# A recommendation tower on one core: the side work of a chunk dealt out over other slices, and its G and z2 moved one step earlier

### Which function is being tuned?

```python
def _cin_layer(X0, Xi, W, b):
    H = W.shape[0]
    Wr = W.reshape(H, X0.shape[1], Xi.shape[1])
    return jnp.einsum('hjk,bjd,bkd->bhd', Wr, X0, Xi) + b[None, :, None]
e = jnp.stack([tbl_0[ids[:, 0]], ..., tbl_38[ids[:, 38]]], axis=1)     # (1024, 39, 16)
Xi = X0 = e
for W, b in Ws:                                                       # 3 layers, H = 128
    Xi = _cin_layer(X0, Xi, W, b)
    res.append(Xi.sum(axis=2))
h = jnp.concatenate([z, dense_ctx], axis=1)                           # 384 + 16
h = jnp.maximum(h @ W_top1 + b_top1, 0.0)                             # 512
h = jnp.maximum(h @ W_top2 + b_top2, 0.0)                             # 256
y = h @ W_top3
```

### Which lines change?

All side work gets places by slice and group. G of a chunk now runs from slice 2 to slice 7 of the following step, and its z2 in slices 8 to 13 of that same step, no longer one step later; the dense transpose and half of the MLP's first layer follow in slices 13 and 15, and the rest of the MLP in slices 0 to 2 of the next. X0's transposes are at slices 6, 6, 9 and 10. VectorE makes X1's low half at the end of slice 6 (and still in 15), and the two sums of z0 in slice 0 and slice 8; the sum of the two is taken on GpSimd, and its bias goes into the bias of the MLP once, in the setup. First-layer matmuls in slice 0 come later in the slice, and the gathers and GpSimd's blocks follow the new places. Cut to its core:

```diff
-    TWO_AT = (6, 9)
-    Z2_SLICES, Z2_FROM, Z2_AT_ONCE = (0, 1, 2), 4, 2
-    DENSE_SLICE = 2
-    H1_SLICE, H1_AT = 3, (6, 7, 8, 9)
-    H2_SLICE = 4
-    Y_SLICE, Y_AT = 5, 7
-    COPY_SLICE, CUR_FROM, MOVE_SLICE = 2, 4, 5
-    X0T_SLICES = (6, 7)
-    G_FIRST = 8
+    COPY_AT, CUR_FROM, MOVE_AT = (2, 2), 4, (5, 2)
+    X0T_AT, X0T_OUT_AT, X0T_BANK = ((6, 0), (6, 2), (9, 9), (10, 9)), ((6, 3), (6, 5), (10, 3), (11, 3)), (0, 1, 1, 1)
+    FIRST_REP_AT = (6, 6)
+    G_AT = ((2, 7), (3, 1), (3, 4), (3, 7), (4, 1), (4, 4), (4, 7), (5, 1), (5, 4), (5, 7), (6, 5), (6, 7), (6, 9),
+            (7, 1), (7, 3), (7, 5))
+    G_OUT_AT = [(d, g + 3) if g < 7 else (d + 1, g - 7) for d, g in G_AT]
+    G_BEFORE_X0T = sum(at < X0T_AT[0] for at in G_AT)
+    Z2_PLACES = ([(8, g) for g in range(10) for _ in range(2 if g in (4, 6) else 1)]
+                 + [(d, g) for d in range(9, 14) for g in ((0, 1, 2, 7, 8) if d > 10 else (0, 1, 2, 6, 7, 8))])
+    Z2_OUT_AT = (14, 3)
+    DENSE_AT, DENSE_OUT_AT = (13, 9), (14, 3)
+    H1_AT, H1_LATER = ((15, 5), (15, 8), (0, 1), (0, 4)), 2
+    H1_OUT_AT = (1, 1)
+    H2_AT, H2_OUT_AT = ((1, 7), (1, 9)), (2, 2)
+    Y_AT, Y_OUT_AT = (2, 5), (2, 8)
+    assert len(Z2_PLACES) == FIELDS
...
-    L0_AT = [(1, 2) if d == D - 1 else (3, 5) for d in range(D)]
+    L0_AT = [(7, 9) if d == 0 else (1, 2) if d == D - 1 else (3, 5) for d in range(D)]
 
     X1_HI_AT = {1: (6, 7), 0: (15, 4)}
-    X1_LO_AT = {1: (7, 1), 0: (15, 6)}
-    Z0_AT = {1: (7, 7), 0: (15, 8)}
-
-    MID, MOVE_MID, HI_MID, G_EARLY = 3, 2, 7, 8
+    X1_LO_AT = {1: (6, 9), 0: (15, 6)}
+    Z0_AT = {0: (0, 4), 1: (8, 4)}
+    Z0_ADD_SLICE = 9
+
+    HI_AT = 7
     MADE_MID, LO_MID = 1, 7
-    BLOCK_FIRST, BLOCK_SLOTS = 7, 4
-
-    GATHERS = (3, 3, 3, 3, 3, 0, 6, 5, 1, 1, 2, 2, 1, 2, 1, 3)
+    BLOCK_SLOTS = 4
+
+    GATHERS = (4, 3, 2, 2, 2, 0, 7, 8, 2, 1, 2, 1, 2, 1, 1, 1)
     INDEX_SLICE = 6
     LATE = sum(GATHERS[:INDEX_SLICE])
...
-                if mlp:
-                    after(sp, dense_ps, c - 2)
-                    sp.dma_start(dense_raw[:, :], dense_ctx[bass.ds((c - 2) * P, P), :]).then_inc(dense_in, 16)
+                if previous:
+                    after(sp, dense_ps, c - 1)
+                    sp.dma_start(dense_raw[:, :], dense_ctx[bass.ds((c - 1) * P, P), :]).then_inc(dense_in, 16)
...
-                    if previous and BLOCK_FIRST <= d < BLOCK_FIRST + G_GROUPS // 2:
-                        for i in range(2):
-                            make_block(2 * (d - BLOCK_FIRST) + i)
...
+                    if previous:
+                        for r in range(G_GROUPS):
+                            if G_AT[r][0] == d + 1:
+                                make_block(r)
+                    if layer1 and d == Z0_ADD_SLICE:
+                        pool.wait_ge(z0_summed, 2 * (c + 1))
+                        nc.gpsimd.tensor_tensor(z0[:, odd, :], z0_part[:, :], z0[:, odd, :],
+                                                ALU.add).then_inc(z0_ready, 1)
...
+                def evacuate_x0t(q):
+
+                    after(act, x0t_ps, 4 * (c + 1) + q + 1)
+                    if layer1:
+                        for s in range(2):
+                            after(act, pair_in[s], loads(c + 1, s))
+                    after(act, rep_in, 16 * PER_TILE * 2 * (c + 1))
+                    nc.scalar.activation(x0_t[:, q * BANK:(q + 1) * BANK], side[0:WRAPPED, X0T_BANK[q], :],
+                                         ACT.Copy).then_inc(x0t_ready, 1)
+
+                def side_work(d, g):
+
+                    if previous and (d, g) in G_OUT_AT:
+                        evacuate_g(c - 1, G_OUT_AT.index((d, g)))
+                    if following and (d, g) in X0T_OUT_AT:
+                        evacuate_x0t(X0T_OUT_AT.index((d, g)))
+                    if previous and (d, g) == Z2_OUT_AT:
...
+            dve.wait_ge(bias_ps, 1)
+            nc.vector.tensor_tensor(btop1[:, :], side[:, 1, 0:M1 // P], btop1[:, :], ALU.add).then_inc(bias_sums, 1)
...
-                def z0_half(chunk, half, slot):
-
-                    if half == 1:
-                        after(dve, h1_ps, chunk - 1)
-                    dst = z0_part[:, :] if half == 0 else z0[:, slot, :]
+                def z0_half(half):
+
+                    if half == 0:
+                        after(dve, z0_ready, c)
+                    else:
+                        after(dve, h1_ps, c - 1)
+                    dst = z0_part[:, :] if half == 0 else z0[:, odd, :]
                     nc.vector.tensor_reduce(
                         by_group(dst), l0_ps[:, :].rearrange("p (d b g) -> p b g d", b=SAMPLES_PER_G, g=G_GROUPS),
                         AX.X, ALU.add).then_inc(z0_summed, 1)
-                    if half == 1:
-                        after(dve, z0_summed, 2 * chunk + 2)
-                        nc.vector.scalar_tensor_tensor(out=dst, in0=z0_part[:, :], scalar=b0_sum[:, 0:1],
-                                                       in1=dst, op0=ALU.add, op1=ALU.add).then_inc(z0_ready, 1)
...
+            pe.wait_ge(top_in, 96)
+            pe.wait_ge(bias_sums, 2)
+            for m in range(M1 // P):
+                last = nc.tensor.matmul(side[:, 1, m:m + 1], wtop1[:, 0, m * P:(m + 1) * P], b0_sum[:, :],
+                                        start=True, stop=True)
+            last.then_inc(bias_ps, 1)
...
-                    if mlp and d in Z2_SLICES:
-                        j0 = Z2_AT_ONCE * (GROUPS * Z2_SLICES.index(d) + g - Z2_FROM)
-                        if j0 == 0:
-                            after(pe, g_ready, G_GROUPS * (c - 1))
-                        for j in range(max(j0, 0), min(j0 + Z2_AT_ONCE, FIELDS)):
-                            last = nc.tensor.matmul(side[:, 0, 0:P], w2_t[:, j * H:(j + 1) * H], g_t[:, j, :],
-                                                    start=(j == 0), stop=(j == FIELDS - 1))
-                            if j == FIELDS - 1:
-                                last.then_inc(z2_ps, 1)
...
+                    for j in range(FIELDS):
+                        if not previous or Z2_PLACES[j] != (d, g):
+                            continue
+                        if j == 0:
+                            after(pe, g_ready, G_GROUPS * c)
+                        last = nc.tensor.matmul(side[:, 0, 0:P], w2_t[:, j * H:(j + 1) * H], g_t[:, j, :],
+                                                start=(j == 0), stop=(j == FIELDS - 1))
+                        if j == FIELDS - 1:
+                            last.then_inc(z2_ps, 1)
+                    if previous and (d, g) == DENSE_AT:
+                        after(pe, dense_in, 16 * c)
+                        if following:
+                            after(pe, x0t_ready, 4 * (c + 2))
                         nc.tensor.transpose(side[0:DENSE, 1, 0:P], dense_raw[:, :], ident[:, :]).then_inc(dense_ps, 1)
-                    if mlp and d == H1_SLICE and g in H1_AT:
-                        m = H1_AT.index(g)
-                        if m == 0:
-                            after(pe, z2_ready, c - 1)
-                            after(pe, z0_ready, c - 1)
-                            after(pe, dense_ready, c - 1)
-                        for k, z in enumerate((z0[:, odd, :], g_t[:, FIELDS, :], z2_sb, dense_t[:, :])):
-                            last = nc.tensor.matmul(side[:, 1, m * P:(m + 1) * P],
-                                                    wtop1[:, k, m * P:(m + 1) * P], z,
-                                                    start=(k == 0), stop=(k == 3))
-                        if m == M1 // P - 1:
-                            last.then_inc(h1_ps, 1)
-                    if mlp and d == H2_SLICE and g in TWO_AT:
+                    if (d, g) in H1_AT:
+                        m = H1_AT.index((d, g))
+                        later = m >= H1_LATER
+                        if mlp if later else previous:
+                            if m == 0:
+                                after(pe, z2_ready, c)
+                                after(pe, z0_ready, c)
+                                after(pe, dense_ready, c)
+                            slot = odd if later else 1 - odd
+                            for k, z in enumerate((z0[:, slot, :], g_t[:, FIELDS, :], z2_sb, dense_t[:, :])):
+                                last = nc.tensor.matmul(side[:, 1, m * P:(m + 1) * P],
+                                                        wtop1[:, k, m * P:(m + 1) * P], z,
+                                                        start=(k == 0), stop=(k == 3))
...
+                    if following and (d, g) in X0T_AT:
+                        q = X0T_AT.index((d, g))
                         if q == 0:
-                            after(pe, h2_ready, c - 1)
-                            after(pe, y_ready, c - 1)
-                            after(pe, g_ready, G_GROUPS * (c - 1))
                             after(pe, e_mid_ready, c + 2)
```

(135 more changed lines are left out.)

### What does the profiler show before the change?

How to read it: one execution, slowest core, us unless ns; L and a number is a source line. 1 busy time by engine, 2 the same in 40 slices (tenths; PEclk the granted TensorE clock), 3 DMA queues, 4 the chain that set the end, 5 groups by cost and what they waited for, 6 DMA issues and landing times.

```text
span 1386.9 us, 23238 instructions
## 1 busy us (share of the span) xinstructions
PE 1277.4 (92%) x6029; PEld 1041.8 (75%) x6029; DVE 1082.3 (78%) x2681; ACT 1042.6 (75%) x3356; POOL 893.5 (64%) x663
## 2 busy tenths in 40 slices
PE   3179999999999999999999999999999999999986
PEld 3147777777888787887878777887878788887775
DVE  3068999988877988789877988789877988779940
ACT  2228888878877888788867888688877888688842
POOL 6658676877776687667867597667876266441111
PEclk8559999999999999999999999999999999999998
DMA  6243223413232223303242223313233123310010
GB/s 221 42 115 68 46 72 80 106 30 83 67 97 46 48 63 85 92 21 80 62 108 50 52 63 74 92 33 72 56 90 79 32 68 83 89 32 9 18 39 0
DMA packets 71116, 92.39 MB, mean 67 GB/s; under 512 B 31776, under 2 KB 53792, under 8 KB 69696
## 3 DMA queue, kind: packets, MB, share of 16 engines
q1 hardware_dynamic: 60836, 87.75, 24.4%
q0 software_dynamic: 9984, 2.58, 2.1%
q10 hardware_dynamic: 156, 0.48, 0.1%
HBM read 21.03 MB, written 10.95 MB: 23 GB/s over the span
## 4 chain that ended last, share of the span: by engine, by line
PE 70%; POOL 8%; DVE 7%; issue 6%; DMA 3%; ACT 2%; SPq 2%; ACTq 0%; DVEq 0%; POOLq 0%
PE ring L938 16%; PE ring L940 15%; PE ring L939 15%; PE side L856 5%; POOL e_in L397 4%; PE side L915 4%; PE l_ps L843 4%; PE l_ps L845 3%; PE l_ps L844 3%; DVE terms L785 3%; DVE x_s L741 2%; PE side L871 2%; POOL pairs L429 2%; DMA x_rep<-x_t 2%; POOL pairs_lo L440 2%
## 5 line engine op out<-in xcount | busy, mean ns | idle before, releaser
L626 ACT ACTIVATE terms<-ring,e_both 128x128 f32<-128x128 f32 x2944 | 836.3, 399 | 221.9 <-PE ring L940 219.9
L938 PE MATMUL ring<-w_hi,x_hi 128*128 128x512 f32 (+1 forms) x1280 | 544.8, 426 | 31.4 <-DVE terms L785 27.7
L785 DVE SCALAR_TENSOR_TENSOR terms<-ring,e_both,terms 128x128 f32<-128x128 f32 x1792 | 508.2, 344 | 62.7 <-PE ring L940 58.0
L940 PE MATMUL ring<-w_hi,x_lo 128*128 128x512 f32 (+1 forms) x1280 | 499.7, 390 | 0.0
L939 PE MATMUL ring<-w_lo,x_hi 128*128 128x512 f32 (+1 forms) x1280 | 498.2, 389 | 0.0
L741 DVE TENSOR_REDUCE x_s<-terms 128x32 f32<-128x800 f32 x512 | 488.9, 976 | 0.1
L440 POOL TENSOR_TENSOR pairs_lo<-pairs,pairs_hi 117x1024 fp32r<-117x1024 f32 (+1 forms) x104 | 250.2, 2406 | 191.6 <-ACT pairs_hi L532 190.6
L397 POOL DMA_INDIRECT e_in<-in_tbl,idx x312 | 306.1, 981 | 88.3 <-issue 79.4
L938 PEld LDWEIGHTS ring<-w_hi,x_hi 128*128 128x128 f32 x1280 | 242.8, 190 | 103.0 <-DVE terms L785 42.1
L429 POOL TENSOR_TENSOR pairs<-x_rep,pairs 117x1024 f32<-117x1024 f32 (+1 forms) x104 | 250.3, 2407 | 92.3 <-DMA pairs<-x_t 89.3
L939 PEld LDWEIGHTS ring<-w_lo,x_hi 128*128 128x128 f32 x1280 | 243.4, 190 | 49.2
(11 more groups left out here) (65 smaller groups left out, 610.6 us busy)
## 6 DMA issues: line engine op xcount, KB each, us to landing
pairs<-x_t SPq DMA_DIRECT2D x312, 156.0 KB
x_scratch<-x_s SPq DMA_DIRECT2D x32, 256.0 KB, 2.2
x_r<-x_scratch SPq DMA_DIRECT2D x8, 1024.0 KB, 6.0
x_rep<-x_t SPq DMA_DIRECT2D x45, 156.0 KB
g_t<-in_L_rec_W SPq DMA_DIRECT2D x2, 2496.0 KB, 9.5
e_in<-in_tbl,idx POOLq DMA_INDIRECT x312
x_scratch<-e_both SPq DMA_DIRECT2D x8, 312.0 KB, 7.2
xb<-x_scratch SPq DMA_DIRECT2D x8, 312.0 KB, 3.9
```

Of the source, the lines that this page charges most:

```text
L626: last = nc.scalar.activation(term(d, ACT_BEFORE[d][g] + i), twos(ring[:, (GROUPS * d + g) % RING, i * H:(i + 1) * H]), ACT.Copy, scale=sc ...
L785: nc.vector.scalar_tensor_tensor(out=acc, in0=y, scalar=scale_of(j, d), in1=acc, op0=ALU.mult, op1=ALU.add).then_inc(dve_unit, 1)
L938: nc.tensor.matmul(acc, x1_hi[:, x], w1_hi[:, w], start=True, stop=False)
L940: nc.tensor.matmul(acc, x1_lo[:, x], w1_hi[:, w], start=False, stop=True).then_inc(y_group, 1)
```

### How fast was the old version?

| what | value |
|---|---|
| time, median of 3 runs | 1389.95 us (1387.94 to 1392.07) |
| the profiled execution | 1388.79 us, its span 1386.9 us |
| busy share PE, VectorE, ScalarE, GpSimd | 92%, 78%, 75%, 64% |
| start to start on TensorE: ring matmul of 512 / 384 columns | 0.23 / 0.18 us |
| chain: MLP of a step, 4 x 0.89 (L871), 2 x 0.89 (L880), 0.34 (L888); X0's transposes, 4 x 0.45 (L900) | 7.5 us |
| chain: VectorE's first sum in two slices near the end of step 7, two slices apart, starts at 1292.14 and 1308.25 | two slices in 16.1 us |
| PE waits, ring L938 on VectorE's terms | 27.7 us in 22 waits |
| PE waits, ring L938 on VectorE's X1 low half | 2.6 us in 1 wait |
| ACT: one G evacuation (L539), one upper pair tile (L532) | 0.46, 1.1 us |
| ACT: three terms at the end of the last slice | 0.89 us |
| POOL: one block for G (L451), one pair tile's product (L429) | 0.73, 2.4 us |
| X2 to DRAM, and back regrouped, issue to landing | 2.2, 6.0 us |

### What did the forecast say?

TensorE was taken to bound the steady steps nearly everywhere. Full steps -18.5 us, step 7 -1.5, step 1 +6 and tail -4.5 summed to -18.5; the forecast was 1373 us, 8 in 10 between 1362 and 1388.

### What happened to the run time?

Run time went down by 1.0%.

The changed kernel takes 1375.62 us (1373.84 to 1377.35, 4 runs) against 1389.02 us before: ratio 0.9897, 95% interval 0.9884 to 0.9909, so 13.4 us faster. The forecast was 1373 us. The spans of the two profiled executions are 1373.2 and 1386.9 us.

A forecast was written before the change was run, and what follows sets the result against it.

The forecast's parts named there:

- Idle time of about 5 us a step on TensorE, to be won: In a steady step TensorE has roughly 153 us of work in 158.4 us, so about 5 us are idle.
- VectorE's two extra pieces in slices 7 and 15 as the cause, and their new places as the cure: VectorE, with x_lo (1.27 us) and z0 (1.21) in slices 7 and 15, holds TensorE; one each in four slices ends it.
- -18.5 us in the five full steps: Each of the five full steps wins 3.7 us, with ScalarE tight in slices 5 and 7.
- +6 us for the first chunk's z2 and half an MLP layer in step 1: This work enters step 1 and adds 10.5 us, of which perhaps 4.5 fill idle time there, leaving +6 us.
- -1.5 us in step 7: Step 7, counted apart from the five full steps, gets 1.5 us shorter.
- -4.5 us in the tail: After the last ring matmul, G waits for X2 until about 15 us instead of 19.4, though 8.97 us of z2 goes.
- The sum: Over the whole kernel, the terms for full steps, step 7, step 1 and tail add to -18.5 us.
- The strongest way to the other side, G waiting for its blocks or evacuations in six slices: G, three to a slice, waits 1 to 1.5 us in six slices a step: 1402 us; slower overall had chance 0.10.

### Why was the prediction right, and where its steps were off?

The main cause: TensorE's side work now lies where TensorE used to outrun VectorE and ScalarE. A full step went from 158.6 to 155.0 us, and with VectorE's X1 and z0 work put back to its old places, all else changed, it still takes 155.7 us: 2.9 of the 3.5 us come with the deal of G, z2, MLP and transposes, 0.6 with VectorE's part on top of it. That kernel is at 0.9941 (0.9925 to 0.9958) of the time before, the whole change at 0.9897 (0.9884 to 0.9909), while VectorE's part alone on the kernel before is at 0.9992 (0.9983 to 1.0002).

By the time of the whole kernel VectorE's part thus has a larger share than by the step: some 6 of the 13.4 us. Half of that lies in step 4. Steps 2 to 5 are two passes of a loop of two steps, so the engines go back to the loop's head before step 4, and what this return costs changes from kernel to kernel: counted as what step 3 takes more than step 2, and step 4 more than step 5, it is 2.1 us before, 4.7 in the changed kernel, 7.6 with VectorE's part put back and 6.1 with VectorE's part alone. Without step 4, steps 2 to 6 won 13.7 us, 11.0 of them with the deal alone. Whether VectorE's new places spare a part of the return, or its cost merely fell out so in these kernels, is not shown.

**Idle time of about 5 us a step on TensorE, to be won: right in the main.** A step lasted 158.4 us for some 153 us of work, which is an estimate. In the step looked at the trace has 3.7 us of waits on TensorE, the longest 1.72 us in slice 8, 1.40 us in slice 0 and 0.38 us in slice 9. The changed step has 1.0 us of them and at 155.0 us is 2 us above the estimate.

**VectorE's two extra pieces in slices 7 and 15 as the cause, and their new places as the cure: half right.** The waits were for VectorE's terms, in the slice after each. But moving its work alone took 0.8 us off a step: the wait of slice 8 went, and 0.9 us came back in slice 9, where ScalarE stood 1.66 us at a pair tile that GpSimd had not made. That second wait was hidden behind the first, and the prediction did not see it. The whole kernel gained nothing measurable, since step 4, after the loop's return, grew by 3.2 us (161.53 against 158.36). Slices 7 and 8 together held 15.6 us of TensorE's work (7.7 and 7.9) and took 16.5 us even with VectorE's work moved away, 17.4 before. G and z2 give them 17.9 us (8.4 and 9.5), which is work taken from slices that it made longer, and they take 18.05 us; with VectorE's work at its old places TensorE waits only 0.62 us for it in slice 8, instead of 1.72, and 0.3 us in slice 0, instead of 1.6, behind a slice 15 that now has half an MLP layer. The prediction counted TensorE's fuller slices as a condition, but named VectorE's places as the gain.

How the 2.9 us divide between G and z2 in those slices and the earlier transposes is not settled. The earlier transposes with VectorE's part, G and z2 unmoved, reach 157.2 us a step and 0.9972 (0.9959 to 0.9986) of the time; what is left to 155.0 is by difference what G, z2 and the rest of the deal bring. G and z2 moved without the earlier transposes was not tried, nor z2 in its new slices without being a step earlier.

**-18.5 us in the five full steps: mis-sized, -13.7 us.** An undisturbed step gave 3.4 to 3.5 us, near the 3.7 counted. Step 6 gave 2.5, mostly because its slice 9 was already shorter before (9.45 us). And step 4, the first after the loop's return, gave nothing (158.36 and 158.40 us). The end of step 3 belongs to it: before, the return cost 2.3 us there and nothing in slice 0 of step 4; after, 1.4 us there and 3.2 us in slice 0 of step 4, together 2.3 us more. The prediction had no term for the return. VectorE began slice 0 late, after 3.69 us of idle time, and the z0 sum now stands in just that slice: TensorE waited 2.14 us for it, and the granted clock fell to the 1.2 GHz level. TensorE's timeline and stretches of the changed kernel there:

```profile
715.20 0.49 PE L854 MATMUL l_ps<-pairs_hi,v_hi 117*128 117x512 f32 x1 [2.14 <-DVE z_part L707]
```

```profile
712.00:716.00 4.00, 1.80 (x8) 1.16 (x8) 4.00 (x9) 2.51 (x8) 2.84 (x3) 1.00 0.03 3
716.00:720.00 4.00, 4.00 (x13) 3.37 (x12) 2.01 (x5) 0.90 (x3) 3.32 (x2) 0.57 0.22 66
```

What the clock cost there shows in the kernel that only has more matmuls in the tail: with the same wait, 2.13 us, but the clock at 1.00 behind it, its step 4 took 156.79 us, 1.6 us less.

Writing VectorE's steps out cut that wait to 0.65 us, but the time stayed (0.9892, 0.9875 to 0.9908): GpSimd's second gather of slice 1 came 7.19 us after its work before (5.54 us in the changed kernel), and TensorE waited 3.04 us for a pair tile in slice 2 instead. The Trainium skill, page "Runtime: NRT & Kernel Launch", section "Instruction fetch mechanics", says that a taken branch whose target is not in the window already fetched makes the engine fetch it by DMA before it goes on, and that this is a reason to unroll. The trace agrees in part: the profile's DMA list has 11 packets of the kind that it calls instruction from 700 to 712 us, where VectorE's 3.69 us lie, against 2 from 858 to 870 us, around the start of the next step. From 700 to 712 us (packets, MB, share of 16 engines):

```profile
q8 instruction: 3, 0.05, 1.7%
q14 instruction: 8, 0.07, 1.5%
```

From 712 to 725 us the list has none, so GpSimd's 5.54 us, which end at 725.01 us, have no such packet beside them, and their cause stays open. Which engine a packet was for is not shown, and unrolling one engine of several gained nothing here.

**+6 us for the first chunk's z2 and half an MLP layer in step 1: +4.1 us.** TensorE's waits in that step fell by 4.0 us (7.5 to 3.5) and not by the 4.5 counted, but a fall of the clock went with them: before, TensorE waited 2.65 us for a pair tile in slice 4, and behind that the granted clock was 0.50, which the 0.99 to 1.00 given ahead of the prediction, over longer stretches, does not show. The same stretch of the changed kernel has 1.00. Before:

```profile
281.00:284.00 3.00, 3.00 (x8) 2.31 (x7) 0.00 (x0) 2.16 (x8) 2.54 (x3) 0.50 0.42 109
```

Not foreseen: +1.5 us in step 0, in its slices 0, 1 and 7.

**-1.5 us in step 7: -3.5 us.** Its slices 0 to 3, which z2 left, went from 46.8 to 39.8 us, and the slices behind them took up only half of that.

**-4.5 us in the tail: the wait right, the sum off by 2 us.** G starts 4.4 us earlier, 16.2 us after the start of the last ring group instead of 20.6, as counted. The terms named for it (about 4, 2.2 and 6.0) make 12.2 us and not the 15 that the sum used; reading X2 back took 8.5 us here. But G now follows 9.04 us in which TensorE has nothing to do, with a granted clock of 0.52, the 1.2 GHz level, in the stretch from 1327 to 1334 us, and the 16 G matmuls took 12.75 us instead of 11.08. The tail gave 2.6 us. With 36 idle-filling matmuls in the wait the clock stayed at 1.00, the 2.4 GHz level, and G took 11.01 us.

**The sum.** -18.5 us from 1389.95 make 1371.5 us; the forecast said 1373. The five full steps, the tail and step 0 came out worse than counted by 4.8, 1.9 and 1.8 us, step 1 and step 7 better by 1.9 and 2.0. So the forecast was nearer to the measured time than its terms were, by luck.

**The strongest way to the other side, G waiting for its blocks or evacuations in six slices: did not happen.** G's only wait on the list of TensorE's waits is the 9.0 us in the tail; slices 3 to 5 with three G each take 9.8 us, which is their work.

### What carries over to other kernels?

Where one engine is busy nearly all the time, side work on it is best put into the stretches where it would outrun its partners: there it fills waits, as the 2.9 us a step did here. A wait taken away may show another right behind it, so an edit that removes only the first may win less than that wait, and a part that helps in company can cost 0.8% alone. The parts of a change are better compared in undisturbed steps than by the whole time, where a loop's return alone differed by 5.5 us between these kernels. Work dropped from a tail that covered a transfer wins only up to that transfer, and the idle time left can cost TensorE's clock in the next stage.

### What did the runs show of the hardware?

In the kernel with the earlier transposes alone matmuls of 512 columns started, after a wait of 2.04 us in slice 8, 0.43 us apart for some 3 us, and the granted clock of that stretch of 4 us was 0.57; after the 1.72 us wait at the same place in the kernel before it did not fall. The step took 160.3 us instead of 158.6. The length of the wait does not tell it alone: in slice 0 of step 4 the clock fell to 0.57 after 2.14 us in the changed kernel, and stayed at 1.00 after 2.13 us in the one with the filled tail. The return of the loop of two steps, counted as what step 3 took more than step 2, and step 4 more than step 5, cost 2.1 to 7.6 us in the profiled executions, at other places in other kernels.
